# A message-passing layer whose nodes are sorted by double blocks and whose edges gather a table of linear maps

### What does this kernel compute?

```python
h = maximum(layernorm(x), 0)                       # 3125 x 160
xj0, xj1 = split(h[dst])                           # 50000 x 64, 50000 x 32 x 3
m0 = (e0 * xj0 @ wm000 + (xj1 . r) @ wm110 / sqrt(3)) / sqrt(96)
m1 = ((xj0 @ wm011) * r + e0 * xj1 @ wm101) / sqrt(96)
d0, d1 = xj0 @ lm0 / sqrt(64), xj1 @ lm1 / sqrt(32)
agg = segment_sum(merge(m0 + d0, m1 + d1), src, 3125)
u0, u1 = tp(h, agg, wu000, wu011, wu101, wu110)    # bilinear
ud0, ud1 = h0 @ lu0 / sqrt(64), h1 @ lu1 / sqrt(32)
out = x + h + merge(u0 + ud0, u1 + ud1)
```

### What does the change do?

Edges are sorted by 13 double blocks of 250 nodes, in lists of 121 x 16 instead of 116 x 16 edges: 26 lists and 217 groups. Beside the lists TensorE turns each block of h and multiplies it by the message weights that do not depend on the edge. A row of the new table in HBM has 448 numbers: the linear map of h (160), the map that the edge's scalar multiplies (160), the one that its vector multiplies (32), and the vector part of h (96). The linear part of the update is made in the same products and written back over x. The gathers fetch table rows. For each edge ScalarE scales 160 columns, and VectorE forms two products of 96 columns, a sum of 160 and a reduction to 32. TensorE sums 192 columns and, into the last 96 of the first 160, another 96, for each of the two one-hot halves. G has 192 columns a node instead of 544, and in the update only 32 of them still go through a weight; the others are passed on by a product with the identity. The first 16 instead of 19 output columns of the vector products are reduced by way of GpSimd.

```diff
     assert B * NB == N and B <= P and M0 + V == D
+
+    NS = -(-NB // 2)
     REC = 6
 
 
-    PP, T, W, SPLIT = 116, 16, 8, 2
+    PP, T, W, SPLIT = 121, 16, 8, 2
     HT = T // 2
     LEN = PP * T
-    assert (LEN + NB * (W - 1)) // W <= SPLIT * P
+    assert (LEN + NS * (W - 1)) // W <= SPLIT * P
...
-    GH, GD, GR, GV = 0, D, 2 * D, 2 * D + 3 * M0
-    GW = GV + M1
-    HALF = GW // 2
-    NCH = -(-GW // P)
-    GREST = GW - (NCH - 1) * P
+
+
+    ZB, ZS, ZH, TW = D, 2 * D, 2 * D + M1, 2 * D + M1 + V
+    ZW = TW + V
+    GW = D + M1
...
+    table = nc.dram_tensor("table", (N, TW), f32, kind="Internal").ap()
...
+                for b in range(NB):
+                    slot = b % 2
+                    sp.wait_ge(s["hT_copied"], 2 * b + 2)
+                    sp.dma_start(h0t_dram[b, :, :], hT[:, slot, :]).then_inc(h0T_stored[slot], 16)
+                    sp.wait_ge(s["tab_copied"], b + 1)
+                    for r0, r1 in SPLITS:
+                        sp.dma_start(tv[r0:r1, b, 0:ZH], tab[r0:r1, slot, :]).then_inc(tab_stored[slot], 16)
+                    if b == 17:
+                        sp.wait_ge(s["h_ready"], 2 * NB)
+                        for r0, r1 in SPLITS:
+                            sp.dma_start(hv[r0:r1, :, :], h_sb[r0:r1, :, :]).then_inc(s["h_stored"], 16)
+                            sp.dma_start(tv[r0:r1, :, ZH:TW], h_sb[r0:r1, :, M0:D]).then_inc(s["h_stored"], 16)
...
+                def copy_table(b):
+
+                    slot = b % 2
+                    act.wait_ge(s["tab_ready"], b + 1)
+                    if b >= 2:
+                        act.wait_ge(tab_stored[slot], 32 * (b // 2))
+                    act.activation(tab[:, slot, :], psTab[0:B, slot, 0:ZH], ACT.Copy).then_inc(s["tab_copied"], 1)
+                    act.activation(hx_sb[:, b, 0:M0], psTab[0:B, slot, ZH:ZH + M0], ACT.Copy).then_inc(s["x_added"], 1)
+                    act.activation(hx_sb[:, b, M0:D].rearrange("p (u k) -> p u k", k=3),
+                                   psTab[0:B, slot, ZH + M0:512].rearrange("p (k u) -> p u k", k=3), ACT.Copy
+                                   ).then_inc(s["x_added"], 1)
...
+                    for b in turned_after(i):
+                        if b > 0:
+                            copy_table(b - 1)
+                        copy_turned(b)
                 stage_list(NL - 1)
+                copy_table(NB - 1)
...
+                def turn_block(b):
+                    pe.wait_ge(s["h_ready"], 2 * b + 2)
+                    if b > 0:
+                        pe.wait_ge(s["hT_copied"], 2 * b)
+                    pe.transpose(psH[0:V, 128:128 + B], h_sb[:, b, M0:D], ident[0:B, 0:B])
+                    pe.transpose(psH[0:M0, 0:B], h_sb[:, b, 0:M0], ident[0:B, 0:B]).then_inc(s["h_turned"], 1)
+
+                def multiply_block(b):
+                    slot = b % 2
+                    pe.wait_ge(s["hT_copied"], 2 * b + 2)
+                    pe.wait_ge(s["U_ready"], 2)
+                    if b >= 2:
+                        pe.wait_ge(s["x_added"], 2 * b - 2)
+                    h0, h1, to = hT[:, slot, :], h1T[:, slot, :], psTab[0:B, slot, :]
+                    pe.matmul(to[:, 0:2 * D].rearrange("p (i f) -> p i f", i=2)[:, :, 0:M0], h0,
+                              U0[:, 0:2 * M0].rearrange("p (i f) -> p i f", i=2), start=True, stop=True)
+                    pe.matmul(to[:, 0:2 * D].rearrange("p (i f) -> p i f", i=2)[:, :, M0:D], h1,
+                              U1[:, 0:2 * V].rearrange("p (i f) -> p i f", i=2), start=True, stop=True)
+                    pe.matmul(to[:, 2 * D:ZH], h0, U0[:, 2 * M0:2 * M0 + M1], start=True, stop=True)
+                    pe.matmul(to[:, ZH:ZH + M0], h0, U0[:, 2 * M0 + M1:], start=True, stop=False)
+                    pe.matmul(to[:, ZH:ZH + M0], ident[0:B, 0:B], hx_sb[:, b, 0:M0], start=False, stop=True)
+                    pe.matmul(to[:, ZH + M0:512], h1, U1[:, 2 * V:], start=True, stop=False)
+                    pe.matmul(to[:, ZH + M0:512].rearrange("p (k u) -> p k u", k=3), ident[0:B, 0:B],
+                              hx_sb[:, b, M0:D].rearrange("p (u k) -> p k u", k=3), start=False, stop=True
+                              ).then_inc(s["tab_ready"], 1)
+
...
+                    for b in turned_after(i):
+                        if b > 0:
+                            multiply_block(b - 1)
+                        turn_block(b)
                 turn_list(NL - 1)
+                multiply_block(NB - 1)
...
-                link(dve.tensor_tensor(OH[:, :, :, :], iota_b[0:PP, None, None, :].broadcast_to([PP, HT, NHL, NB]),
-                                       bv.rearrange("p h t -> p t h").unsqueeze(3).broadcast_to([PP, HT, NHL, NB]),
+                link(dve.tensor_tensor(OH[:, :, :, :], iota_b[0:PP, None, None, :].broadcast_to([PP, HT, NHL, NS]),
+                                       bv.rearrange("p h t -> p t h").unsqueeze(3).broadcast_to([PP, HT, NHL, NS]),
                                        ALU.is_equal))
...
-                            Z[:, slot, j, 0:D], None, h_dram,
+                            Z[:, slot, j, 0:TW], None, table,
                             bass.IndirectOffsetOnAxis(ap=idx[:, t:t + 1], axis=0)).then_inc(gathered[slot], 16)
...
-                        act.activation(Z[:, slot, j, GD:GD + D], Z[:, slot, j, GH:GH + D], ACT.Copy,
+                        act.activation(Z[:, slot, j, ZB:ZS], Z[:, slot, j, ZB:ZS], ACT.Copy,
                                        scale=rec_all[:, t, 5:6]).then_inc(q["edge_products"], 1)
-                        for k in range(1, 3):
-                            lo = GR + k * M0
-                            act.activation(Z[:, slot, j, lo:lo + M0], Z[:, slot, j, GH:GH + M0], ACT.Copy,
-                                           scale=rec_all[:, t, 2 + k:3 + k]).then_inc(q["edge_products"], 1)
...
-                        block_products(block_at(g, 4))
+                    pe.wait_ge(q["one_hots"], GT * (g + 1))
                     pe.wait_ge(q["products"], 3 * g + 3)
-                    pe.wait_ge(q["edge_products"], 3 * GT * (g + 1))
                     if g >= NPART:
                         pe.wait_ge(q["G_added"], g - NPART + 1)
-                    for j in range(GT):
-                        for i in range(2):
-                            last = pe.matmul(gp[0:B, slot % NPART, i, 0:HALF], O[:, slot, j, :],
-                                             Z[:, slot, j, i * HALF:(i + 1) * HALF], start=j == 0, stop=j == GT - 1)
+                    for i in range(2):
+                        to = gp[0:B, slot % NPART, i * GW:(i + 1) * GW]
+                        for j in range(GT):
+                            of = O[:, slot, j, i * B:(i + 1) * B]
+                            pe.matmul(to, of, Z[:, slot, j, 0:GW], start=j == 0, stop=False)
+                            last = pe.matmul(to[:, M0:D], of, Z[:, slot, j, TW:ZW], start=False, stop=j == GT - 1)
                     last.then_inc(q["G_part_ready"], 1)
...
-                dve.memset(G[:, 0:13, :, :], 0.0).then_inc(q["G_zeroed"], 1)
-                dve.memset(G[:, 13:NB, :, :], 0.0).then_inc(q["G_zeroed"], 1)
+                dve.memset(G[:, :, :], 0.0).then_inc(q["G_zeroed"], 1)
                 dve.wait_ge(q["numbers_made"], 1)
-                dve.wait_ge(q["G_zeroed"], 2)
...
                 def products(g):
                     slot, turn, h = g % NSLOT, g // NSLOT, g % 2
-                    c = rec_all[:, g * GT:(g + 1) * GT, :]
                     zs = Z[:, slot, :, :]
+                    vecs = rec_all[:, g * GT:(g + 1) * GT, 2:5].unsqueeze(3).broadcast_to([P, GT, 3, M1])
                     dve.wait_ge(recs_loaded[load_of(g)], 16)
                     if turn > 0:
                         dve.wait_ge(q["G_part_ready"], g - NSLOT + 1)
-                    dve.tensor_tensor(O[:, slot, :, :], nodes[:, None, :].broadcast_to([P, GT, B]),
-                                      c[:, :, 0:1].broadcast_to([P, GT, B]), ALU.is_equal).then_inc(q["products"], 1)
+                    for j in range(GT):
+                        dve.tensor_scalar(O[:, slot, j, :], nodes[:, :], rec_all[:, g * GT + j, 0:1], None, ALU.is_equal
+                                          ).then_inc(q["one_hots"], 1)
                     dve.wait_ge(gathered[slot], 16 * GT * (turn + 1))
-                    dve.tensor_tensor(rv[:, h, :, :, :], zs[:, :, M0:D].rearrange("p j (k u) -> p j k u", k=3),
-                                      c[:, :, 2:5].unsqueeze(3).broadcast_to([P, GT, 3, M1]), ALU.mult
-                                      ).then_inc(q["rv_step"], 1)
-                    dve.tensor_tensor(zs[:, :, GR:GR + M0], zs[:, :, 0:M0], c[:, :, 2:3].broadcast_to([P, GT, M0]),
-                                      ALU.mult).then_inc(q["products"], 1)
+                    dve.tensor_tensor(rv[:, h, :, :, :], zs[:, :, ZH:TW].rearrange("p j (k u) -> p j k u", k=3),
```

(116 more changed lines are left out.)

238 lines of the change are left out of this document (85 added, 153 removed).

### Where does the old version spend its time?

The page is one execution under the profiler, slowest core; times in us unless marked ns, Lnnn a source line. Parts: engine busy times, 40 slices in busy tenths (PEclk is TensorE's granted clock), DMA queues, the critical chain, the costliest instruction groups (busy, mean ns, idle before and its releaser), DMA issues. The chain is left out here.

```text
span 1234.5 us, 21911 instructions
## 1 busy us (share of the span) xinstructions
PE 1010.5 (82%) x6195; PEld 749.3 (61%) x6195; DVE 981.7 (80%) x1611; ACT 773.3 (63%) x2720; POOL 933.1 (76%) x744
## 2 busy tenths in 40 slices
PE   0157886388888888888888887979999999999998
PEld 0057886366565656666665665656666666666665
DVE  8999994777777777777777766766999999999997
ACT  1003410466667667777776675756888888888883
POOL 2025876777777777777777777748999999999996
PEclk9668888699999999999999999997999999999998
DMA  6000020952322222222222224213333333333330
GB/s 151 0 2 8 12 76 14 107 130 69 74 69 75 69 72 70 73 69 72 71 72 68 73 71 106 65 46 71 81 79 79 79 79 79 79 79 79 79 79 8
DMA packets 90231, 84.33 MB, mean 68 GB/s; under 512 B 54502, under 2 KB 78808, under 8 KB 90156
## 3 DMA queue, kind: packets, MB, share of 16 engines
q1 hardware_dynamic: 65676, 43.29, 16.8%
q0 software_dynamic: 24480, 40.19, 13.3%
HBM read 75.84 MB, written 7.58 MB: 68 GB/s over the span
## 5 line engine op out<-in xcount | busy, mean ns | idle before, releaser
L805 PE MATMUL G_part<-Z,O 128*125 128x272 f32 x1896 | 482.5, 405 | 123.5 <-DVE G L840 69.1
L694 POOL DMA_INDIRECT Z<-h_dram,idx x474 | 458.3, 967 | 145.2 <-issue 138.6
L805 PEld LDWEIGHTS G_part<-Z,O 128*125 128x125 f32 x1896 | 348.1, 191 | 243.8 <-DVE Z L832 159.8
L741 ACT ACTIVATE Z<-Z,rec_all 128x160 f32<-128x160 f32 x474 | 198.9, 420 | 184.1 <-DMA Z<-h_dram,idx 183.4
L745 ACT ACTIVATE Z<-Z,rec_all 128x64 f32<-128x64 f32 x948 | 270.8, 333 | 0.0
L971 ACT ACTIVATE pairs<-agg,hs 125x64 f32<-125x64 f32 x784 | 201.6, 336 | 0.0
L840 DVE TENSOR_TENSOR G<-G,G_part 125x544 f32 x237 | 168.7, 712 | 8.6 <-PE G_part L805 7.7
L826 DVE TENSOR_TENSOR rv<-Z,rec_all 128x192 f32<-128x192 f32 x237 | 84.8, 358 | 94.8 <-DMA Z<-h_dram,idx 94.3
L367 PE MATMUL list_sums<-work 116*96 116x128 f32 x864 | 111.4, 295 | 58.4 <-DVE work L514 51.6
L1140 POOL TENSOR_TENSOR q<-hs,agg 125x1024 f32<-125x1024 f32 x75 | 142.3, 1925 | 17.2 <-ACT agg L958 15.1
L823 DVE TENSOR_TENSOR O<-node_numbers,rec_all 128x250 f32<-128x250 f32 x237 | 98.4, 415 | 63.0 <-issue 55.7
(11 more groups left out here) (165 smaller groups left out, 1333.3 us busy)
## 6 DMA issues: line engine op xcount, KB each, us to landing
hb<-h0t_dram SPq DMA_DIRECT2D x50, 500.0 KB, 5.5
Z<-h_dram,idx POOLq DMA_INDIRECT x474
hx_sb<-in_x SPq DMA_DIRECT2D x1, 1750.0 KB
h_dram<-h_sb SPq DMA_DIRECT2D x1, 1750.0 KB
hblk<-h_dram SPq DMA_DIRECT2D x25, 70.0 KB
hs<-h_dram SPq DMA_DIRECT2D x25, 70.0 KB
out<-res SPq DMA_DIRECT2D x25, 70.0 KB
rec_dram<-zeros SPq DMA_DIRECT2D x1, 1422.0 KB, 10.7
```

The source lines that it names most:

```text
L694: pool.indirect_dma_start(Z[:, slot, j, 0:D], None, h_dram, bass.IndirectOffsetOnAxis(ap=idx[:, t:t + 1], axis=0)).then_inc(gathered[slot] ...
L741: act.activation(Z[:, slot, j, GD:GD + D], Z[:, slot, j, GH:GH + D], ACT.Copy, scale=rec_all[:, t, 5:6]).then_inc(q["edge_products"], 1)
L805: last = pe.matmul(gp[0:B, slot % NPART, i, 0:HALF], O[:, slot, j, :], Z[:, slot, j, i * HALF:(i + 1) * HALF], start=j == 0, stop=j == GT - 1)
```

### How long did it take before?

| | us |
|---|---|
| median of three runs | 1236.65 |
| the profiled execution | 1236.59 |
| its span | 1234.5 |
| TensorE, VectorE, ScalarE, GpSimd busy | 1010.5, 981.7, 773.3, 933.1 |

### Faster or slower?

Run time went up by 1.7%.

The kernel became slower: 1256.65 us is the median of four runs (1255.32 to 1257.46), beside 1236.38 us for the kernel before on the same chip. The ratio is 1.0168, with a 95% interval of 1.015 to 1.0187. I had predicted 1218 us, with 1178 to 1260 as the range: the measured time lies inside it, near its upper end, but on the other side of the kernel before.

What follows compares the result with a forecast made beforehand. It took VectorE and TensorE to bound the list stage, a 2.78 us group pace the edge sums, GpSimd and VectorE the update near 15 us a block. Terms +15 - 8 - 25 = -18 us gave 1218 us, range 1178 to 1260.

Steps and rivals of the forecast that it cites:

- that TensorE could take in part of 70 us: Sorting stage: 70 us of new TensorE work, on an engine over 80% busy, lengthens the stage by only about 15 us.
- 70 us of new work on TensorE: Beside the lists: two transposes and seven two-pass products a block at 158 to 217 ns, about 2.8 us a block.
- 20 us won before the first list: Sorting stage: 13 instead of 25 blocks halve VectorE's one-hot and prefix operations, so about 20 us go before the first list.
- a few for one list less: Sorting stage: one list less is a saving counted within the expected growth of about 15 us, with no size of its own.
- +15: Sorting stage: expected to grow by about 15 us in all, the first term of the sum.
- The saving on zeroing G: Less time zeroing G, counted in the sorting stage within its growth of about 15 us, with no size of its own.
- 2.78 us a group: Edge sums: expected pace, GpSimd hardly setting it any more; the stage takes 603 us against 611, 8 us less.
- summed the operations to 2.7: Edge sums: VectorE's one-hots, products, reduction, 320-wide sum and G addition make 2.7 us a group.
- The strongest way to the other side: Edge sums: 125-column weight loads pace 16 passes at 185 ns, 2.95 us a group; sums 640 us, kernel about 1258; slower overall 0.33.
- sixteen short passes take 2.4 to 2.9 us: Edge sums: TensorE has 16 passes a group instead of 8, put at 2.4 to 2.9 us.
- +15, +29 and -25 us: The risk's terms by stage: sorting +15, edge sums 640 us against 611, update -25; the forecast gave about 1258 us.
- The update went as forecast: Update: TensorE sheds ten stacked-weight passes and four transposes a block; GpSimd and VectorE hold it near 15 us, 25 us less.

### Why was the prediction wrong?

**The main cause is TensorE's time for the table, put between the lists.** Before the change TensorE made only the lists there. Now it makes, for each of 25 blocks, fourteen passes and two transposes, 2.5 us a block. The stage is 43 us longer, although its first list starts 20.5 us earlier. With h stored block by block in both, the kernel without the products took 1191.6 us and the one with them 1250.8, and the sorting stage was 53.0 us shorter without them. With four passes instead of fourteen for the same columns the kernel took 1225.8 us instead of 1256.7, below the 1236 us of the kernel before. That last run kept the copies, the stores and the waits, so ten passes a block are worth 31 us by themselves, more than the 20 us by which the kernel became slower. The four passes that stay, at 1.16 us a block, are another 29 us by estimate, so the 53.0 need no share for the copies and their waits; a run that takes out only these was not made.

**The step that failed: that TensorE could take in part of 70 us.** The forecast had the pieces. It counted 70 us of new work on TensorE (2.8 us a block; 2.5 by the timeline, 53.0 us in all by the two kernels with h stored block by block), 20 us won before the first list (20.5), and a few for one list less. Those add up to some 45 us more, which is what came (+42.9). I wrote +15, on the unsaid idea that TensorE, "over 80% busy", would hide the rest in its idle time. It had too little of it. From the first list product to the last, 71.2 to 206.3 us, TensorE stood 22.8 us before the change: had all of that been filled, the stage would still have grown by some 22 us. And next to nothing of it was filled. After the change, from 50.7 to 252.3 us, TensorE stands 22.0 us, and its busy time has grown from 112.3 to 179.6 us. Before, 13.9 us of the idle time lay in front of the third and the fifth list, where TensorE waited for VectorE. After, 11.3 us still lie there, 1.9 in front of the first product for the table, which starts at 89.1 us behind the fifth list, and 8.7 behind that, 5.5 of them the gap told below. That the products start so late is only in part because h isn't there yet. ScalarE (timeline of the kernel after, lines picked) has made the first block at 75.6 us and copies it turned at 88.6:

```profile
75.05 0.54 ACT L409 ACTIVATE h_sb<-hx_sb,nrm 125x96 f32<-125x96 f32 x1
...
88.61 0.29 ACT L377 ACTIVATE hT<-psH 64x125 f32<-64x125 f32 x1
```

Between the two the order of the program holds it: TensorE turns the first block only behind its fifth list, at 86.8 us, and stands 6.3 us in front of that list. An earlier turn was not tried. The waits of the kernel after from 50 to 252 us (who waited for whom, us in all, times, longest) show the roles turned round:

```profile
DVE work L616 <- PE list_sums L450: 66.0, 14, 16.4
...
PE psTab L468 <- ACT h1T L378: 10.1, 5, 5.5
```

VectorE, which had set the pace with TensorE before, now stands 66.0 us waiting for list products, against 1.6 us before. The saving on zeroing G, which the forecast put into this stage, lies behind its end: VectorE zeroes G from 219.2 us before and from 261.7 us after, and from the opening of the second stage to the first addition it takes 21.5 and 21.8 us.

**A side cause that I didn't price: the burst of the stores of h.** Behind the products of block 17 the kernel puts four large stores of h into the queue of the small ones. Timeline of the kernel after, lines picked from 204 to 225 us:

```profile
204.98 5.22 SPq L277 DMA_DIRECT2D h_dram<-h_sb  x1
...
215.99 0.27 ACT L377 ACTIVATE hT<-psH 64x125 f32<-64x125 f32 x1 [4.49 <-DMA h0t_dram<-hT]
...
216.47 0.79 PE L468 MATMUL psTab<-U,hT 64*125 64x128 f32 x2 [5.52 <-ACT h1T L378]
...
220.93 4.47 PE L450 MATMUL list_sums<-work 121*96 121x128 f32 x20
```

ScalarE waits 4.49 us for the store of a turned block queued behind the burst, and TensorE stands 5.52 us. The granted clock of 210 to 220 us is 0.60 (the lower level, 1.2 GHz, is 0.50) and of 220 to 230 us 0.72, after 1.00 from 200 to 210 us: the pair of passes at 216.47 us takes 0.79 us where the same pair took 0.48. The Trainium skill ("TensorE: Matmul & The Clock Gate", Part 1) has idleness throttle TensorE to 1.2 GHz until it has been active for a while; by that rule a gap costs more than its length, and the trace agrees. The clock also fell where the burst had no part: to 0.66 from 150 to 160 us, behind a stand of 0.90 us. The Trainium skill also states ("DMA: Bandwidth & Descriptors", section on queues, rings and completion order) that within a ring descriptors are consumed in order; the two waits, 4.49 us here and 23.2 us in the kernel whose table was filled from h by large stores, ten in all, agree with it. With the stores of h spread over the blocks the 5.5 us gap was down to 0.9 and the kernel took 1250.8 us, some 6 us less, which its single runs (1244.9 to 1258.8) don't fix well. Its second stage opened 13.7 us earlier, but about half of that had been won before the burst, at a higher granted clock.

**Edge sums: the pace was right, the reason half right.** The forecast said 2.78 us a group, with VectorE no longer hidden behind GpSimd's gathers. The additions to G come every 2.77 us (597.5 us over 216 intervals) against 2.50 before (590.6 over 236; the forecast took 2.55). 20 groups fewer give back 50 us at the old pace, and the slower pace of the 217 that stay takes 57. VectorE's timeline of the kernel after shows both parts:

```profile
504.14 0.74 DVE L823 TENSOR_SCALAR O<-node_numbers,rec_all 128x250 f32<-128x250 f32 x2 [2.33 <-issue]
...
514.22 0.60 DVE L823 TENSOR_SCALAR O<-node_numbers,rec_all 128x250 f32<-128x250 f32 x2
514.74 0.35 DVE L826 TENSOR_TENSOR rv<-Z,rec_all 128x192 f32<-128x192 f32 x1
515.01 0.35 DVE L828 TENSOR_TENSOR Z<-Z,rec_all 128x192 f32<-128x192 f32 x1
515.28 0.48 DVE L832 TENSOR_TENSOR Z<-Z 128x320 f32<-128x320 f32 x1
515.87 0.37 DVE L835 TENSOR_REDUCE Z<-rv 128x64 f32<-128x192 f32 x1
516.16 0.54 DVE L843 TENSOR_TENSOR G<-G,G_part 125x384 f32 x1
516.62 0.64 DVE L823 TENSOR_SCALAR O<-node_numbers,rec_all 128x250 f32<-128x250 f32 x2
...
526.53 0.73 DVE L823 TENSOR_SCALAR O<-node_numbers,rec_all 128x250 f32<-128x250 f32 x2 [2.33 <-issue]
```

Within a run of groups VectorE goes without a gap, at 2.40 us (514.22 to 516.62) to 2.50 (516.62 to 519.12 in the same trace). Before every eighth group it stands 2.33 us where it loads the block numbers of the next eight groups into registers. Eight groups take 22.39 us (504.14 to 526.53), 2.80 each, of which the stand is 0.29 and the rest 2.51. I had summed the operations to 2.7, which is 0.2 too much since neighbours overlap (though a one-hot took 0.36 us and not 0.29), left out the stand, and put 2.78. That the total came out at 2.77 is luck: the two errors nearly cancelled. That VectorE is the limit is shown by two runs: with 128 of the 160 columns left out of its sum the pace was 2.55 us and the kernel took 1214.4 us, although TensorE's work and the length of the gathered rows were unchanged; with TensorE's passes halved the pace stayed at 2.76. At 2.55 the next limit is close: GpSimd's two gathers of 1.27 us. The stage still came out 16 us longer than forecast (619.3 against 603), by its start: from its opening to the first addition it takes 21.8 us (21.5 before), which the 611 us of before held and 217 x 2.78 us did not.

**The strongest way to the other side was the wrong one.** The forecast named as its main risk that weight loads of 185 ns pace the sixteen short passes, 2.95 us a group and 1258 us in all. In the trace a row of four passes (two of 192 columns, two of 96) takes 0.54 us, sixteen 2.2 us, and with half of them gone the pace stayed. 185 ns is how long a weight load with 125 columns lasts in the trace of before; two in a row take 0.29 us (after the change, at 507.23 us), since they overlap, so it is not the distance from one to the next. The sum that led to it was loose too. I wrote that sixteen short passes take 2.4 to 2.9 us, but 158 to 217 ns each make 2.5 to 3.5. The 158 ns came from passes of 160 columns and fit them (ten in a row take 1.71 us before the change), and the 217 ns from pairs that stand alone, where the end of the second pass counts in full. By its own terms (+15, +29 and -25 us on 1236.65) the forecast of the risk also gives 1256 us and not 1258. That the measured time is the same is luck: it came by another mechanism in another stage.

**The update went as forecast.** 29.8 us less against 25. With the stacked message weights gone from TensorE a block takes 15.0 us instead of 16.2, and VectorE and GpSimd are both 98% busy, TensorE still 97.8%. With the same code in this stage it took 374.9 to 379.2 us over the seven kernels profiled after the change, so some 4 us of the 29.8 are not fixed. How the gain divides between the passes taken away and the narrower addition on GpSimd was not tried.

### What carries over to other kernels?

When work is moved under another stage, add up how long its engine stands idle in that stage, where that time lies and when the work's inputs and its place in the program come: here TensorE was 83% busy over the lists, but the 23 us that it stood were less than the 30 us or so that the forecast hid in them, and over half of them lay in front of the fifth list, behind which the products begin. Write the terms of the sum down and add them; a term "hidden in idle time" needs a stretch of the trace that shows the idleness. And price small 32-bit products by passes: joining products that share weights, four passes in place of fourteen for the same 512 columns, gave 31 us here, in a kernel that left out the addition of x.

### What was not expected of the hardware?

A gather of 128 rows by index costs GpSimd the same for 1,792 bytes a row (0.969 us) as for 640 (0.964). The DMA rate went from 71 to 168 GB/s, and with VectorE's sum narrowed the groups came every 2.55 us at 183 GB/s, so the longer rows were not what set the pace. In the products of the table a pair of passes with 32 columns took 0.24 us until the next, the same as a pair with 96. Behind four large stores in its queue one small store let ScalarE wait 4.5 us, behind ten 23.2.
